# Attention in threes of key tiles, with two score buffers of three banks, part of the row sums on VectorE and the inverse row sums through memory

**Trace summary.** The page is one execution under the profiler, slowest core; times in us unless marked ns, Lnnn a source line. Parts: engine busy times, 40 slices in busy tenths (PEclk is TensorE's granted clock), DMA queues, the critical chain, the costliest instruction groups (busy, mean ns, idle before and its releaser), DMA issues.

```text
span 2892.1 us, 42004 instructions; the slowest of 8 cores (2880.3 to 2892.1 us)
## 1 busy us (share of the span) xinstructions
PE 2796.1 (97%) x15098; PEld 1237.0 (43%) x15098; DVE 871.1 (30%) x1403; ACT 1493.1 (52%) x1891; POOL 100.2 (3%) x167
## 2 busy tenths in 40 slices
PE   2799999999999999999999999999999999999998
PEld 1344444554333333333333333544444444444443
DVE  3451355654123323233222333650000000000005
ACT  2464566655899999999999997330000000000011
POOL 1000000000000000000000000001000000011100
PEclk8899999999999999999999999999999999999999
DMA  9640233332000000042000000745333433339535
GB/s 207 144 143 33 71 120 132 125 138 77 19 5 8 5 5 5 5 80 46 5 5 19 5 34 1 177 117 100 64 70 73 73 67 65 73 72 143 75 53 189
DMA packets 73925, 205.83 MB, mean 71 GB/s; under 512 B 13224, under 2 KB 42408, under 8 KB 62192
## 3 DMA queue, kind: packets, MB, share of 16 engines
q0 software_dynamic: 50080, 91.91, 19.9%
q1 hardware_dynamic: 23072, 111.16, 11.1%
q10 hardware_dynamic: 576, 0.07, 0.0%
HBM read 273.00 MB, written 22.02 MB: 102 GB/s over the span
## 4 chain that ended last, share of the span: by engine, by line
PE 93%; DMA 2%; ACT 2%; issue 2%; DVE 1%; ACTq 0%; POOL 0%; DVEq 0%; SPq 0%; POOLq 0%
PE S_ps L930 16%; PE yT_ps L944 15%; PE opb L1072 10%; PE gu L1043 10%; PE gu L1055 10%; PE kq_ps L866 10%; PE v_ps L839 7%; PE dn_ps L953 5%; PE cps L1011 4%; PE tp_ps L822 2%; DMA xa<-x_my 1%; PE ssq_ps L873 1%; DMA wu_sb<-wu_r 1%; PE gu L1059 1%; PE t_ps L1026 1%
## 5 line engine op out<-in xcount | busy, mean ns | idle before, releaser
L736 ACT ACTIVATE P_sb<-S_ps 128x1024 bf16<-128x1024 f32 x1024 | 969.3, 1029 | 89.4 <-PE S_ps L930 86.4
L930 PE MATMUL S_ps<-qth,KV_sb 128*128 128x512 bf16 x2048 | 611.7, 380 | 1.8 <-DVE KV_sb L433 1.8
L944 PE MATMUL yT_ps<-P_sb,KV_sb 128*128 128x512 bf16 x2048 | 609.0, 379 | 0.6 <-ACT P_sb L736 0.3
L793 ACT ACTIVATE hid<-gu 128x512 bf16<-128x512 f32 x86 | 51.3, 597 | 574.5 <-PE gu L1060 574.5
L1043 PE MATMUL gu<-xn2T,wg_sb 128*128 128x512 bf16 x1376 | 312.1, 380 | 3.2 <-DMA wu_sb<-wu_r 3.2
L1055 PE MATMUL gu<-xn2T,wu_sb 128*128 128x512 bf16 x1376 | 311.0, 379 | 0.0
L930 PEld LDWEIGHTS S_ps<-qth,KV_sb 128*128 128x128 bf16 x2048 | 179.3, 98 | 292.0 <-issue 114.1
L944 PEld LDWEIGHTS yT_ps<-P_sb,KV_sb 128*128 128x128 bf16 x2048 | 197.5, 98 | 246.5 <-issue 14.5
L1072 PE MATMUL opb<-wdq_sb,hid 128*128 128x512 bf16 x1376 | 302.4, 379 | 0.0
L606 DVE TENSOR_TENSOR hid<-hid,gu 128x512 bf16<-128x512 bf16 x86 | 59.1, 687 | 577.9 <-ACT hid L793 577.9
L1043 PEld LDWEIGHTS gu<-xn2T,wg_sb 128*128 128x128 bf16 x1376 | 134.4, 98 | 165.8 <-issue 5.6
(11 more groups left out here) (114 smaller groups left out, 1959.8 us busy)
## 6 DMA issues: line engine op xcount, KB each, us to landing
xa<-x_my SPq DMA_DIRECT2D x72, 1024.0 KB, 5.3
wg_sb<-wg_r POOLq DMA_DIRECT2D x43, 512.0 KB, 5.1
wu_sb<-wu_r POOLq DMA_DIRECT2D x43, 512.0 KB, 7.2
wdq_sb<-wd POOLq DMA_DIRECT2D x40, 512.0 KB, 9.1
KV_sb<-wq_r POOLq DMA_DIRECT2D x16, 512.0 KB, 74.1
wo_sb<-woT POOLq DMA_DIRECT2D x4, 2048.0 KB, 35.6
out<-xa SPq DMA_DIRECT2D x8, 1024.0 KB, 6.3
x2r<-out SPq DMA_DIRECT2D x8, 1024.0 KB, 6.5
```

The source lines that it names most:

```text
L736: a.activation(P_sb[G % 8][:, :], S_ps[SLOT[G]][:, :], AF.Exp).then_inc(e_done, 1)
L930: mm = te.matmul(S_ps[SLOT[i]][:, j * 512:(j + 1) * 512], KVh[:, h // NKV, kt * 128:(kt + 1) * 128], qth[h % 2][:, qb * 512:(qb + 1) * 512 ...
L944: mm = te.matmul(yT_ps[:, :], KVh[:, kvh, NT + kt * 128:NT + (kt + 1) * 128], P_sb[G % 8][:, j * 512:(j + 1) * 512], start=(kt == 0), stop ...
```

**Starting point.**

| what | before |
|---|---|
| time, median of 3 runs | 2893.98 us |
| time of the profiled execution | 2893.62 us |
| span of its slowest core | 2892.1 us |
| TensorE busy | 2796.1 us (97%) |
| ScalarE busy | 1493.1 us (52%) |
| VectorE busy | 871.1 us (30%) |
| granted TensorE clock, mean of that core | 0.990 |
| share of the chain that ended last: scores, values, row sums | 16%, 15%, 5% |

**Task.**

```python
q = _rms_norm(q); k = _rms_norm(k)
k = jnp.repeat(k, rep, axis=1); v = jnp.repeat(v, rep, axis=1)
attn = jnp.einsum('bhqd,bhkd->bhqk', q, k) * scale
attn = jax.nn.softmax(attn, axis=-1)
y = jnp.einsum('bhqk,bhkd->bhqd', attn, v)
vn = v / jnp.maximum(jnp.linalg.norm(v, axis=-1, keepdims=True), L2_EPS)
y = y - jnp.sum(y * vn, axis=-1, keepdims=True) * vn
...
x = x + _layernorm(_L0_attn_ref(_layernorm(x)))
x = x + _layernorm(_L0_ffn_ref(_layernorm(x)))
```

**Change tried.** A unit's 64 key tiles are taken in threes, which run on across units, so that one three can hold tiles of two units. There are two score buffers of 1,536 columns instead of three of 1,024. For ten threes of each unit VectorE adds the exponentials into an SBUF accumulator, folds it to 512 columns, and splits it into a high and a low bf16 part; two matmuls against ones bring it into the row sums. TensorE sums the other 34 tiles, in four blocks for each unit. The correction is now made on the undivided output, and the dot products, one matmul for each unit, use the bank of the row sums. The row sums go to memory, come back spread over the partitions, are inverted there as 128 by 4, go to memory again and come back broadcast to all partitions, and the division comes last. The scratch memory of the software DMA is halved to make room.

```diff
-    nc = bass.Bass("TRN2", target_bir_lowering=False)
+    nc = bass.Bass("TRN2", target_bir_lowering=False, dynamic_dma_scratch_size=8192)
...
+    dnd = [nc.dram_tensor(f"dnd{i}", [4, 512], F32, kind="Internal").ap() for i in range(2)]
+    rdd = [nc.dram_tensor(f"rdd{i}", [1, 512], F32, kind="Internal").ap() for i in range(2)]
...
-    S_ps = [ps(bC, f"S_ps{i}", [128, 1024], F32) for i in range(3)]
+    S_ps = [ps(bC, f"S_ps{i}", [128, 1536], F32) for i in range(2)]
...
+    NKT = NU * NALL
+    NX = (NKT + 2) // 3
+    tiles = lambda X: range(3 * X, min(3 * X + 3, NKT))
+    DVE_X, ROUNDS, DOTS = [], {}, {}
+    LAST_X = [(NALL * u + NALL - 1) // 3 for u in range(NU)]
+    for u in range(NU):
+        xa_ = (NALL * u + 2) // 3
+        inside = list(range(xa_, (NALL * u + NALL) // 3))
+        DVE_X.append([inside[i] for i in (3, 4, 6, 7, 9, 10, 12, 13, 15, 16)])
+        end = LAST_X[u]
+        for lo, hi in ((xa_ - 1, inside[2]), (inside[5], inside[8]), (inside[11], inside[14]), (inside[17], end)):
+            after = inside[3] if hi == inside[2] else hi
+            ks = [T for X in range(max(lo, 0), hi + 1) if X not in DVE_X[u] for T in tiles(X) if T // NALL == u]
+            ROUNDS[after] = (u, ks, hi == inside[2], hi == end)
+        if u >= 1:
+            DOTS[inside[1]] = u - 1
+    NADD = len(DVE_X[0]) - 1
+    assert sorted(T for u, ks, a, z in ROUNDS.values() for T in ks) == \
+        [T for T in range(NKT) if T // 3 not in DVE_X[T // NALL]]
+    ROUND_N = {X: i + 1 for i, X in enumerate(sorted(ROUNDS))}
+    UNIT_R = [ROUND_N[LAST_X[u]] for u in range(NU)]
+    SUMMED = {T // 3: ROUND_N[X] for X in sorted(ROUNDS) for T in ROUNDS[X][1]}
+    ADDED = {X: NADD * u + max(k, 1) for u in range(NU) for k, X in enumerate(DVE_X[u])}
+    USED = {X: X + 1 for X in range(NX)}
+    Y_N = {u: i + 1 for i, u in enumerate(u for u in range(NU) if u % 3 != 2)}
...
+        for u in range(NU):
+            s.wait_ge(dnc_done, u + 1)
+            s.dma_start(out=dnd[u % 2], in_=dnc_sb[0:128:32, :]).then_inc(dnd_out, 16)
+            h = (u + 3) // 2
+            if u % 2 == 1 and h < NH:
+                s.dma_start(out=qth[h % 2][:, :], in_=qtd[:, h * TPC:(h + 1) * TPC]).then_inc(qth_in[h % 2], 16)
+
+            if u == 24:
+                for t in range(2):
+                    s.dma_start(out=xa2[t][:, :], in_=x_my[t * 128:(t + 1) * 128, :]).then_inc(xr_in[t], 16)
+            s.wait_ge(dnd_out, 16 * (u + 1))
+            s.dma_start(out=dred_sb[:, :].rearrange("p (r c) -> p r c", r=4),
+                        in_=dnd[u % 2].rearrange("r (p c) -> p r c", c=4)).then_inc(dred_in, 16)
+            s.wait_ge(rc_done, u + 1)
+            s.dma_start(out=rdd[u % 2].rearrange("o (p c) -> p (o c)", c=4), in_=rc_sb[:, 4:8]).then_inc(rdd_out, 16)
+            s.wait_ge(rdd_out, 16 * (u + 1))
+            s.wait_ge(corr_done, u)
+            s.dma_start(out=rdn_sb[:, :], in_=rdd[u % 2].broadcast_to([128, 512])).then_inc(rdn_in, 16)
...
-        def correct(h, dots, lo, hi, k):
-            vnT = vnT_sb[:, (h // NKV) * TPC + lo: (h // NKV) * TPC + hi]
-            v.wait_ge(dot_done, k)
-            v.tensor_tensor(dv_sb[:, lo:hi], dots, vnT, ALU.mult).then_inc(dot_read, 1)
-            v.wait_ge(dot_read, k)
-            v.tensor_tensor(YT_sb[:, h * TPC + lo: h * TPC + hi], yTs_sb[:, lo:hi], dv_sb[:, lo:hi],
-                            ALU.subtract).then_inc(corr_done, 1)
-        for u in range(NU):
+        def vn_of(u):
             h, qb = divmod(u, 2)
-            if qb == 0 and h >= 1:
-                correct(h - 1, S_ps[DOT_SLOT[h - 1]][:, :], 0, TPC, h)
-            if u == NU - 1:
-                correct(h, S_ps[DOT_SLOT[h]][:, 0:512], 0, 512, NCORR - 1)
-            half = slice(qb * 512, (qb + 1) * 512)
-            vnT = vnT_sb[:, (h // NKV) * TPC + qb * 512: (h // NKV) * TPC + (qb + 1) * 512]
-            v.wait_ge(y_done, u + 1)
+            return vnT_sb[:, (h // NKV) * TPC + qb * 512: (h // NKV) * TPC + (qb + 1) * 512]
+        def unit_end(u):
+            if u % 3 == 2:
+                v.wait_ge(pv_done, USED[LAST_X[u]])
+            else:
+                v.wait_ge(y_done, Y_N[u])
             v.tensor_copy(yraw_sb[:, :], yT_ps[:, :]).then_inc(yraw_done, 1)
-            v.wait_ge(dn_done, 8 * (u + 1))
-            v.tensor_copy(dsum_sb[:, :], dn_ps[0:32, :]).then_inc(dve_seq, dv.up())
-            for j in range(1, 4):
-                v.wait_ge(dve_seq, dv.n)
-                add = v.tensor_tensor(dsum_sb[:, :], dn_ps[32 * j:32 * j + 32, :], dsum_sb[:, :], ALU.add)
-                if j < 3:
-                    add.then_inc(dve_seq, dv.up())
-            add.then_inc(dsum_done, 1)
-            v.wait_ge(dsum_done, u + 1)
-            v.reciprocal(rdn_sb[0:32, :], dsum_sb[:, :]).then_inc(dve_seq, dv.up())
-            v.wait_ge(dve_seq, dv.n)
-            for j in range(1, 4):
-                v.tensor_copy(rdn_sb[32 * j:32 * j + 32, :], rdn_sb[0:32, :]).then_inc(dve_seq, dv.up())
-            v.wait_ge(dve_seq, dv.n)
-            v.wait_ge(yraw_done, u + 1)
-            v.tensor_tensor(yTs_sb[:, half], yraw_sb[:, :], rdn_sb[:, :], ALU.mult).then_inc(ydiv_done, 1)
-            v.wait_ge(ydiv_done, u + 1)
+            v.wait_ge(dn_done, UNIT_R[u])
+            v.tensor_copy(dnc_sb[:, :], dn_ps[:, :]).then_inc(dnc_done, 1)
             if u == 0:
                 v.wait_ge(vn_in, 16)
-            v.tensor_tensor(yv_sb[:, half], yTs_sb[:, half], vnT, ALU.mult).then_inc(yv_done, 1)
-        correct(NH - 1, cps[5][:, :], 512, TPC, NCORR)
+            v.wait_ge(yraw_done, u + 1)
+            v.tensor_tensor(yv_sb[:, :], yraw_sb[:, :], vn_of(u), ALU.mult).then_inc(yv_done, 1)
+            v.wait_ge(dot_done, u + 1)
+            v.tensor_tensor(dv_sb[:, :], dn_ps[:, :], vn_of(u), ALU.mult).then_inc(dot_read, 1)
+            v.wait_ge(dot_read, u + 1)
+            v.tensor_tensor(yraw_sb[:, :], yraw_sb[:, :], dv_sb[:, :], ALU.subtract).then_inc(dve_seq, dv.up())
+        def inverse(u):
+            v.wait_ge(dred_in, 16 * (u + 1))
+            v.tensor_reduce(rc_sb[:, 0:4], dred_sb[:, :].rearrange("p (r c) -> p c r", r=4), AX.X, ALU.add).then_inc(dve_seq, dv.up())
+            v.wait_ge(dve_seq, dv.n)
+            v.reciprocal(rc_sb[:, 4:8], rc_sb[:, 0:4]).then_inc(rc_done, 1)
+        def divide(u):
+            h, qb = divmod(u, 2)
+            v.wait_ge(rdn_in, 16 * (u + 1))
+            v.wait_ge(dve_seq, dv.n)
+            v.tensor_tensor(YT_sb[:, h * TPC + qb * 512: h * TPC + (qb + 1) * 512], yraw_sb[:, :], rdn_sb[:, :],
+                            ALU.mult).then_inc(corr_done, 1)
+        for u in range(NU):
+            if u >= 1:
+                unit_end(u - 1)
+            for k, X in enumerate(DVE_X[u]):
+                v.wait_ge(e_done, X + 1)
+                P = P_sb[X % 8]
+                if k == 0:
+                    P0 = P
+                elif k == 1:
+                    v.tensor_tensor(pacc_sb[:, :], P0[:, :], P[:, :], ALU.add).then_inc(pacc_done, 1)
+                else:
+                    v.wait_ge(pacc_done, NADD * u + k - 1)
+                    v.tensor_tensor(pacc_sb[:, :], P[:, :], pacc_sb[:, :], ALU.add).then_inc(pacc_done, 1)
+                if k == 2 and u >= 1:
+                    inverse(u - 1)
+                if k == 6 and u >= 1:
+                    divide(u - 1)
+            v.wait_ge(pacc_done, NADD * (u + 1))
+            for k in range(1, 3):
+                v.tensor_tensor(pacc_sb[:, 0:512], pacc_sb[:, 0:512], pacc_sb[:, k * 512:(k + 1) * 512], ALU.add).then_inc(dve_seq, dv.up())
+                v.wait_ge(dve_seq, dv.n)
+            v.tensor_copy(phl_sb[:, 0:512], pacc_sb[:, 0:512]).then_inc(dve_seq, dv.up())
+            v.wait_ge(dve_seq, dv.n)
+            v.tensor_tensor(phl_sb[:, 512:1024], pacc_sb[:, 0:512], phl_sb[:, 0:512], ALU.subtract).then_inc(phl_done, 1)
+        unit_end(NU - 1)
+        inverse(NU - 1)
+        divide(NU - 1)
...
-        for G in range(NU * NG):
-            a.wait_ge(s_done, G + 1)
-            if G >= 8:
-                a.wait_ge(dn_done, (G - 8) // 4 + 1)
-            a.activation(P_sb[G % 8][:, :], S_ps[SLOT[G]][:, :], AF.Exp).then_inc(e_done, 1)
+        for X in range(NX):
+            a.wait_ge(s_done, X + 1)
+            if X >= 8:
+                if X - 8 in ADDED:
+                    a.wait_ge(pacc_done, ADDED[X - 8])
+                    a.wait_ge(pv_done, USED[X - 8])
+                else:
+                    a.wait_ge(dn_done, SUMMED[X - 8])
+            n = 512 * len(tiles(X))
+            a.activation(P_sb[X % 8][:, 0:n], S_ps[X % 2][:, 0:n], AF.Exp).then_inc(e_done, 1)
...
+        def values(X, u):
+            for T in tiles(X):
+                if T // NALL != u:
+                    continue
+                kt = T % NALL
+                if kt == 0 and u >= 1:
+                    te.wait_ge(yraw_done, u)
+                if T == 0:
+                    te.wait_ge(vev_done, NALL)
```

(98 more changed lines are left out.)

**Predicted.** TensorE was taken to set attention's time; 64 us less row-sum work gave 2830 us, and some 15 us lost to ScalarE's pace made 2845 us, range 2818 to 2885, with 0.59 for within 2% and 0.33 for faster by over 2%.

**Effect.** The edit saved 0.61% of the run time.

| what | before | after |
|---|---|---|
| time | 2893.6 us (median) | 2875.1 to 2876.7 us |
| time of the profiled execution | 2893.62 us | 2876.65 us |
| span of its slowest core | 2892.1 us | 2875.1 us |
| TensorE busy | 2796.1 us | 2750.9 us |
| ScalarE busy | 1493.1 us | 1461.1 us |

The change makes the kernel faster by 0.6%: the ratio of the times is 0.9939, with a 95% interval from 0.992 to 0.9959. The gain is about 18 us where 49 were forecast.

A forecast was written before the change was run, and what follows sets the result against it.

The forecast's parts named there:

- The saving on TensorE: Attention's row-sum matmuls: 36 of 64 left per unit, 5.3 us becoming 3.3 us, so 2.0 us less per unit, 64 us over 32.
- its rule: Row-sum blocks on TensorE: four matmuls run side by side, each pass 0.2155 us, plus 0.23 us fixed per block.
- The toll of two score buffers: Threes between row-sum blocks: ScalarE's 1.35 us exponentials pace TensorE's 1.29 us, losing about 0.05 us on half or more, some 15 us.
- what the prediction summed to (64 less 15): Whole kernel: 64 us saved on row sums, less some 15 us lost to ScalarE's pace, giving 2845 us.
- VectorE's add of 1,536 columns: VectorE's adds of exponentials in attention: about 1.75 us each, estimated from 1172 ns for 1024 columns.
- VectorE's work of 23 us for each unit: VectorE in attention: nine adds and the unit's end take about 23 us of a 31 us unit and should hide.
- the small transfers would hide: Row-sum transfers in attention: four small ones per unit should hide, with two waiting points several threes later.
- The prediction's own way to be slower: Unit ends: late row-sum transfer or slower adds delay VectorE; TensorE waits some 4 us each, 128 us, about 2960 us; slower 0.08.

**Why the forecast gain came to about a third.**

**The measured outcome.** The kernel became faster by only 18 us (2893.6 to about 2876) because one unit of attention, the one that starts when the 16 MB load of the output projection's weights is issued, takes 59.75 us instead of the 31.56 us of the others. The new way of inverting the row sums sends them to memory and back twice. In that unit the transfers share the DMA engines with the load: the 8 KB of row sums need 21.0 us to land instead of 2.1, the inverses 9.5 us on their way to memory instead of 2.6, and the 256 KB that come back 12.3 instead of 5.7. VectorE takes its work in a fixed order and stood 15.15 and 14.82 us for them; the adds of the exponentials lay behind these waits, so ScalarE ran out of free buffers and TensorE stood still.

**What shows it.** With the load cut into eight parts that were issued between the units' transfers, the kernel took 2850.84 us and the unit 31.2 us. With the load left whole and VectorE's two waits taken away (a kernel that leaves the division by the row sums out), the unit took 31.2 us too, although the row sums still landed after 20.4 us, and the kernel 2842.7 to 2845.7 us. One part of the delay stays open: the 256 KB of the next head's queries are issued on the same queue just before the row sums come back. The next row sums in that kernel, issued without those queries ahead and 11 us before the load's end, took 12.9 us, so the load alone makes such a transfer late, but the queries' share of the 21.0 us was not measured. With the load issued twice, a second unit took 59.3 us and the kernel at least 2909.6 us. The old kernel had the same load at the same place and lost nothing, since its inversion stayed on VectorE.

**Step by step.** The saving on TensorE was right. The prediction put the row sums at 3.3 us for each unit after 5.3; the block of six matmuls measures 0.64 us against 0.66 by its rule, and the four blocks together 3.2 us for each unit (core 7, 1299 to 1700 us, the time between threes beyond 0.2155 us for each of their other matmuls). The toll of two score buffers was right as well: the prediction let TensorE lose some 15 us because ScalarE's exponentials of 1,536 columns come no faster than every 1.35 us; they come every 1.34 us, and in the same stretch TensorE loses 0.5 us for each unit in the threes without a block, some 17 us for 32. Undisturbed units fell from 33.10 us (31 intervals of one core, 1026.05 us) to 31.56 us, 1.54 us each and 49 us for 32, which is what the prediction summed to (64 less 15). VectorE's add of 1,536 columns took 1.757 us, 1.75 predicted. That estimate scaled the mean of two sizes, nine operations of 1,024 columns at 1225 ns and one of half the width; taken apart, the two give 1.76 us, so the slip did no harm. VectorE's work of 23 us for each unit, measured as 22.6, does hide.

**The step that failed** is the sentence that the small transfers would hide, having two waiting points several threes later. It gave them a delay to hide behind, but no landing time, and never asked what else the DMA engines carry in the same unit. In its place the runs showed waits of 15.15 and 14.82 us and a loss of 28 us in the one unit with the load. On core 7 VectorE waited for the returning row sums in that unit only. For the inverses it waited in 21 of the 32 units, 43.9 us in all, but outside that unit and the last never more than 2.2 us. These short waits did hide nearly whole: with no waits at all a unit took 31.50 us on average, against 31.56. The profile before had the warning: four loads of the output projection's weights (wo_sb), written as 2,048 KB each, with a median of 35.6 us to landing, in the middle of attention, where nothing then depended on a transfer. The prediction's own way to be slower, VectorE late through a late transfer, was the right mechanism, but priced as 4 us at every unit's end and not as 28 us in one unit. That the 2876 us still lie inside the stated 2818 to 2885 us is owed to the width of that range; its sum had no term for this loss.

**The clock.** After TensorE had stood idle in that unit, its granted clock was down to 0.50 over ten microseconds, 1.2 GHz. This is a small part of the 28 us, about 0.8: the row-sum block that ends the unit shows eleven matmuls in 1.86 us at that clock, where another unit's shows twelve in 1.03 us. The run without waits, at 1.00 throughout, shows no fall of its own.

**A smaller rest** is seen in the traces. The last unit's division cannot hide behind a next one: VectorE stands 8.7 us for its inverses on core 7 at the start of the projection, and the projection takes from 123.7 to 127.9 us on the eight cores, against 123.5 to 124.0 before. With the load in parts it took 123.5 to 130.7 us, and without VectorE's waits 123.5 to 125.1 us. That can account for most of the difference between the 2850.84 us with the load in parts and the 2842.7 to 2845.7 us without the waits. No run took this one wait away alone. In sum, some 49 us gained less 28 in one unit and up to 4 in the projection leave about 17 us, where 18 were measured.

**How the queues share the engines.** 8 KB needed 21.0 us beside the load, which came from another engine's queue, and 2.1 us without it. The Trainium skill, "DMA: Bandwidth & Descriptors", section "Queues, rings and completion order", says that each DMA engine goes round the queues that have work and changes only after a whole packet of descriptors. The trace agrees in so far as the small transfer landed long before the load had ended, 25 us after the load's issue where the load took 58.3; no run here shows the packets' size or the order in which they were served.

**What to carry to other kernels.**

Before a compute chain is sent through memory, list what else the DMA engines carry in the same stretch, the loads that cost nothing so far above all: a bulk load that nobody waits for becomes a stall once a small transfer on the critical engine's list shares its time. A wait in the list of an engine that works in order also holds back all that stands behind it, here the adds that free the exponentials' buffers. Where the load can't be avoided, issue it in parts, right after the small transfers have landed: here that gave 2850.84 us instead of 2875.1 to 2876.7.

**What the runs showed of the hardware.**

A transfer of 8 KB, issued from another engine's queue some 4 us after a 16 MB load and behind a 256 KB load on its own queue, took 21.0 us to land, ten times its median of 2.1 us, and 18.8 to 23.3 us at the longest on the eight cores of the three kernels with the whole load. Issued without the 256 KB ahead, 11 us before the load's end, it took 12.9 us. The delays do not follow the size: beside the load 2 KB took 9.5 us and 256 KB took 12.3. Beside that load, with the DMA engines full for some 58 us, TensorE, ScalarE and VectorE ran at their usual pace (unit 16 took 31.2 us without the waits, as it did with the load in parts).
